# New orders of four engines' work within the attention step of a decoder layer

**Profiler page.** The page is one execution under the profiler, slowest core; times in us unless marked ns, Lnnn a source line. Parts: engine busy times, 40 slices in busy tenths (PEclk is TensorE's granted clock), DMA queues, the critical chain, the costliest instruction groups (busy, mean ns, idle before and its releaser), DMA issues.

```text
span 435.6 us, 16168 instructions
## 1 busy us (share of the span) xinstructions
PE 413.4 (95%) x5545; PEld 307.3 (71%) x5546; DVE 319.0 (73%) x790; ACT 300.4 (69%) x683; POOL 280.9 (64%) x471
## 2 busy tenths in 40 slices
PE   8889999999999999999999989879999899999996
PEld 5545655555556556555565556669999899999996
DVE  7568999899998899999999988495344445544444
ACT  7858888778888788788888876442223466666651
POOL 7656768768778677687877845227777554444451
PEclk9999999999999999999999999999999999999999
DMA  5343443544445445454443349942222354540001
GB/s 100 50 85 46 62 66 51 78 53 53 84 64 76 87 64 98 67 73 72 49 59 44 45 61 175 286 102 69 93 86 81 94 137 134 138 112 31 28 31 50
DMA packets 180195, 35.21 MB, mean 81 GB/s; under 512 B 145491, under 2 KB 177622, under 8 KB 180128
## 3 DMA queue, kind: packets, MB, share of 16 engines
q1 hardware_dynamic: 170096, 24.54, 35.5%
q0 software_dynamic: 2816, 6.10, 4.0%
q10 hardware_dynamic: 7216, 3.69, 3.1%
HBM read 20.86 MB, written 15.67 MB: 84 GB/s over the span
## 4 chain that ended last, share of the span: by engine, by line
PE 64%; DMA 14%; SPq 8%; issue 4%; DVE 3%; ACT 3%; POOL 2%; POOLq 0%; DVEq 0%; ACTq 0%
PE psum L816 20%; PE psum L875 10%; DMA attention_out<-on_s 10%; PE psum L628 8%; PE psum L619 8%; SPq L195 8%; PE psum L640 5%; DMA orow<-attention_out 4%; PE psum L650 3%; PE psum L734 2%; ACT oT_s L974 1%; PE psum L607 1%; PE psum L722 1%; PE psum L911 1%; PE psum L695 1%
## 5 line engine op out<-in xcount | busy, mean ns | idle before, releaser
L1386 DVE TENSOR_TENSOR gT<-gT,psum 128x384 f32<-128x384 f32 x66 | 36.6, 554 | 69.5 <-ACT gT L1107 39.6
L1107 ACT ACTIVATE gT<-psum 128x384 f32<-128x384 f32 x70 | 34.0, 487 | 46.8 <-PE psum L816 39.0
L580 POOL DMA_INDIRECT out<-yrow,token x38 | 37.0, 973 | 39.9 <-DVE yrow L1519 35.4
L478 POOL TENSOR_TENSOR k_s<-pT,hmask_sb 128x1024 f32<-128x1024 f32 x32 | 60.9, 1902 | 1.5 <-ACT pT L1023 1.4
L875 PE MATMUL psum<-wdn_sb,gT 128*128 (+1 forms) x420 | 58.3, 275 | 0.0
L816 PE MATMUL psum<-fhT,wtile 128*128 128x128 f32 x456 | 57.1, 275 | 0.0
L816 PEld LDWEIGHTS psum<-fhT,wtile 128*128 128x128 f32 x456 | 53.9, 192 | 0.0
L875 PEld LDWEIGHTS psum<-wdn_sb,gT 128*128 128x128 f32 x420 | 52.5, 192 | 0.6 <-issue 0.4
L444 POOL TENSOR_SCALAR xn_s<-rows_all,mv 128x128 f32<-128x128 f32 x30 | 18.2, 607 | 51.8 <-DVE mv L1194 38.3
L816 PE MATMUL psum<-hT_all,wup_sb 128*128 128x128 f32 x384 | 48.4, 276 | 1.4 <-ACT gT L1107 1.4
L968 ACT COPY prT_x<-psum 128x512 f32<-128x512 f32 x62 | 33.4, 588 | 20.9 <-PE psum L628 20.7
(11 more groups left out here) (183 smaller groups left out, 872.6 us busy)
## 6 DMA issues: line engine op xcount, KB each, us to landing
ring<-sorted_rows SPq DMA_DIRECT2D x30, 130.0 KB
sorted_rows<-nowhere_row SPq DMA_DIRECT2D x38, 65.0 KB, 2.3
wup_sb<-in_wup SPq DMA_DIRECT2D x7, 352.0 KB, 10.6
ring<-in_ctxv SPq DMA_DIRECT2D x64, 32.0 KB, 3.4
attention_out<-on_s SPq DMA_DIRECT2D x62, 32.0 KB, 2.7
orow<-attention_out SPq DMA_DIRECT2D x31, 64.0 KB
sorted_rows<-nowhere_row SPq DMA_DIRECT2D x3, 650.0 KB, 10.4
cross_keys<-in_ctxk ACTq DMA_DIRECT2D x14, 128.0 KB, 3.0
```

The costliest lines, as they stand in the source:

```text
L478: nc.gpsimd.tensor_tensor(k_s[:], pT[:].rearrange("p (b k) -> p b k", b=NB).unsqueeze(2).broadcast_to([P, NB, HG, S]), hmask_sb[:, 0:HG].u ...
L580: pool.indirect_dma_start(out=out, out_offset=bass.IndirectOffsetOnAxis(ap=token[p][:, 0:1], axis=0), in_=yrow[p][:, :], in_offset=None, b ...
L1386: nc.vector.tensor_tensor(g, g, ps_up[p][:, 0:CH * P], ALU.mult).then_inc(sem("f_g"), 1)
```

**Starting point.**

| What | Value |
| --- | --- |
| Measured time, 3 runs | 435.7 us median (434.63 to 440.07) |
| The profiled execution's own time | 437.64 us |
| Its span in the profile | 435.6 us |
| PE (TensorE) busy | 413.4 us (95%) |
| DVE (VectorE) busy | 319.0 us (73%) |
| ACT (ScalarE) busy | 300.4 us (69%) |
| POOL (GpSimd) busy | 280.9 us (64%) |
| Granted TensorE clock | 9 tenths or more in all 40 slices |

**Computes.**

```python
# _L0_attn_ref(x, Wv, bv, Wo, bo), H = 16 heads of DK = 8
p = jnp.einsum('bsd,ed->bse', x, Wv) + bv
p = p.reshape(b, s, h, dk).transpose(0, 2, 1, 3)
q = k = v = p
scores = jnp.einsum('bhqd,bhkd->bhqk', q, k) / math.sqrt(dk)
attn = jax.nn.softmax(scores, axis=-1)
out = jnp.einsum('bhqk,bhkd->bhqd', attn, v)
out = out.reshape(b, s, h * dk)
return jnp.einsum('bsd,ed->bse', out, Wo) + bo
...
# the layer; _layernorm has no weights, xattn has no projections
x = x + _L0_attn_ref(_layernorm(x, axis=-1), L0_attn_Wv, L0_attn_bv, L0_attn_Wo, L0_attn_bo)
x = x + _L0_xattn_ref(_layernorm(x, axis=-1), ctx_1024, ctx_1024)
x = x + _L0_ffn_ref(_layernorm(x, axis=-1), ...)
```

**Change tried.** Within a step, the operations of GpSimd, TensorE, ScalarE and VectorE are put in new orders; each stays in the step where it was. GpSimd makes the keys `k_s` after the normalised rows, the root and the cross residual. TensorE turns the cross output back ahead of the query, and turns `orow` ahead of `xn_p`. ScalarE evicts the values behind `prT_s` and the cross output at the step's end. VectorE takes sums and means first and the residual ahead of `normalise("s")`. The scale of the cross softmax is picked by the unit's parity in place of the step's, which is the same buffer.

```diff
--- before.py
+++ after.py
@@ -467,10 +467,20 @@
                 if live("norm") or live("st_x"):
                     pool.wait_ge(sem("px_ve"), px_turn(t))
                     nc.gpsimd.tensor_tensor(rs[i][:, 1:3], ve[:, 1:3], mhalf[:], ALU.pow).then_inc(sem("px_rs"), 1)
-                if t == 1:
+                if live("norm") or live("st_x"):
                     pool.wait_ge(sem("px_rs"), px_turn(t))
                     pool.wait_ge(sem("px_mean"), px_turn(t))
+                if live("norm"):
                     normed("p", t, u["norm"], xn["p"][:], "p_xT")
+                if live("q"):
+                    if u["q"] >= 2:
+                        pool.wait_ge(sem("x_exp"), G * (u["q"] - 1))
+                    pool.wait_ge(sem("s_ve"), at(u["q"]))
+                    nc.gpsimd.tensor_tensor(rs[i][:, 0:1], ve[:, 0:1], mhalf[:, 0:1], ALU.pow).then_inc(sem("s_rs"), 1)
+                if live("on_x"):
+                    pool.wait_ge(sem("x_on"), at(u["on_x"]))
+                    nc.gpsimd.tensor_tensor(x_all[:, u["on_x"], :], x_all[:, u["on_x"], :],
+                                            on["x"][:].rearrange("p a c d -> p (a c d)"), ALU.add).then_inc(sem("x_x"), 1)
                 if live("proj"):
                     pool.wait_ge(sem("p_pT"), at(u["proj"]))
                     if u["proj"] >= 1:
@@ -478,20 +488,6 @@
                     nc.gpsimd.tensor_tensor(
                         k_s[:], pT[:].rearrange("p (b k) -> p b k", b=NB).unsqueeze(2).broadcast_to([P, NB, HG, S]),
                         hmask_sb[:, 0:HG].unsqueeze(1).unsqueeze(3).broadcast_to([P, NB, HG, S]), ALU.mult).then_inc(sem("s_khd"), 1)
-                if live("norm") or live("st_x"):
-                    pool.wait_ge(sem("px_rs"), px_turn(t))
-                    pool.wait_ge(sem("px_mean"), px_turn(t))
-                if live("norm") and t != 1:
-                    normed("p", t, u["norm"], xn["p"][:], "p_xT")
-                if live("on_x"):
-                    pool.wait_ge(sem("x_on"), at(u["on_x"]))
-                    nc.gpsimd.tensor_tensor(x_all[:, u["on_x"], :], x_all[:, u["on_x"], :],
-                                            on["x"][:].rearrange("p a c d -> p (a c d)"), ALU.add).then_inc(sem("x_x"), 1)
-                if live("q"):
-                    if u["q"] >= 2:
-                        pool.wait_ge(sem("x_exp"), G * (u["q"] - 1))
-                    pool.wait_ge(sem("s_ve"), at(u["q"]))
-                    nc.gpsimd.tensor_tensor(rs[i][:, 0:1], ve[:, 0:1], mhalf[:, 0:1], ALU.pow).then_inc(sem("s_rs"), 1)
                 if live("st_x"):
                     normed("x", t, u["st_x"], h_all[:, u["st_x"], :], None)
                 if t == 2:
@@ -724,6 +720,8 @@
             def body(t, u, live):
                 if t == LAG["q"]:
                     keep_clock(2, bank[3])
+                if live("on_x"):
+                    turn_back("x", u["on_x"])
                 if live("q"):
                     query(u["q"])
                 if live("proj"):
@@ -746,8 +744,6 @@
                     nc.tensor.matmul(ps_bias, bvrows_sb[:], wo_sb[:], start=True, stop=True).then_inc(sem("bias"), 1)
                 if t in (1, 2, 3):
                     keep_clock(1 if t == 1 else 4, bank[3])
-                if live("on_x"):
-                    turn_back("x", u["on_x"])
                 if live("q"):
                     cross_scores(u["q"])
                 if live("soft_s"):
@@ -759,14 +755,14 @@
                     pe.wait_ge(sem("p_v"), at(u["soft_s"]))
                     weigh("s", u["soft_s"], 0, v_s[u["soft_s"] % 2][:])
                     weigh("s", u["soft_s"], 1, v_s[u["soft_s"] % 2][:])
+                if live("out"):
+                    turn_output(u["out"])
                 if live("xT"):
                     pe.wait_ge(sem("p_xn"), at(u["xT"]))
                     if u["xT"] >= 1:
                         pe.wait_ge(sem("p_v"), u["xT"])
                         pe.wait_ge(sem("p_pT"), u["xT"])
                     nc.tensor.transpose(ps_xT, xn["p"][:], id_sb[:]).then_inc(sem("p_xT"), 1)
-                if live("out"):
-                    turn_output(u["out"])
                 if t == FIRST_HT:
                     pe.wait_ge(sem("s_prT"), G * U)
                     turn_rows(0)
@@ -954,12 +950,12 @@
             nc.scalar.activation(warm[:], mhalf[:, 0:1], ACT.Exp)
             act.wait_ge(sem("v_ones"), 4)
 
-            def exp(k, t, u, g):
+            def exp(k, u, g):
                 act.wait_ge(sem(f"{k}_sub"), G * u + g + 1)
                 if k == "x":
                     act.wait_ge(sem("s_rs"), at(u))
                 nc.scalar.activation(pr[k][:, g, :, :], pr[k][:, g, :, :], ACT.Exp,
-                                     scale=rs[t % 2][:, 0:1] if k == "x" else float(DK) ** -0.5).then_inc(sem(f"{k}_exp"), 1)
+                                     scale=rs[u % 2][:, 0:1] if k == "x" else float(DK) ** -0.5).then_inc(sem(f"{k}_exp"), 1)
 
             def turned(k, u, g):
                 act.wait_ge(sem(f"{k}_turn"), G * u + g + 1)
@@ -1022,8 +1018,12 @@
                         act.wait_ge(sem("s_sc"), u["proj"])
                     nc.scalar.activation(pT[:], ps_pT, ACT.Identity, bias=bv_sb[:, 0:1]).then_inc(sem("p_pT"), 1)
                 if live("soft_s"):
-                    exp("s", t, u["soft_s"], 0)
-                    exp("s", t, u["soft_s"], 1)
+                    exp("s", u["soft_s"], 0)
+                    exp("s", u["soft_s"], 1)
+                if live("soft_s"):
+                    turned("s", u["soft_s"], 0)
+                    turned("s", u["soft_s"], 1)
+                bulk_of_step(t)
                 if live("proj"):
                     if u["proj"] >= 2:
                         act.wait_ge(sem("s_pv"), G * (u["proj"] - 1))
@@ -1033,17 +1033,11 @@
                                               ps_v[rows, :].rearrange("p (b a d) -> p b a d", a=HP, b=NB))
                     last.then_inc(sem("p_v"), 1)
                 if live("soft_s"):
-                    turned("s", u["soft_s"], 0)
-                    turned("s", u["soft_s"], 1)
-                bulk_of_step(t)
-                if live("pv_x"):
-                    evicted("x", u["pv_x"])
-                if live("soft_s"):
                     evicted("s", u["soft_s"])
                 if live("out"):
                     output(u["out"])
                 if live("q"):
-                    exp("x", t, u["q"], 0)
+                    exp("x", u["q"], 0)
                 if live("xT"):
                     act.wait_ge(sem("p_xT"), at(u["xT"]))
                     if u["xT"] >= 1:
@@ -1059,7 +1053,9 @@
                 if t == 2:
                     nc.scalar.copy(kx_second, zero[:, 0:1].broadcast_to([P, CHUNK * NB * HG * S])).then_inc(sem("kx_zero1"), 1)
                 if live("q"):
-                    exp("x", t, u["q"], 1)
+                    exp("x", u["q"], 1)
+                if live("pv_x"):
+                    evicted("x", u["pv_x"])
 
             phase_a(body, last=LAST_FULL)
 
@@ -1084,8 +1080,8 @@
             turned_rows(2)
             evicted("x", U - 3)
             turned_rows(3)
-            exp("x", U + 2, U - 2, 0)
-            exp("x", U + 2, U - 2, 1)
+            exp("x", U - 2, 0)
+            exp("x", U - 2, 1)
             exp_last(0)
             turned("x", U - 2, 0)
             turned("x", U - 2, 1)
@@ -1238,38 +1234,42 @@
             X_LOADS = {0: ("l_x0", 16), 2: ("l_x1", 16), 4: ("l_x4", 16), **{n: (f"l_x{n}", 16 if n == RING else 32) for n in range(RING, U, 4)}}
 
             def body(t, u, live):
+                if live("norm"):
+                    if u["norm"] in X_LOADS:
+                        dve.wait_ge(sem(X_LOADS[u["norm"]][0]), X_LOADS[u["norm"]][1])
+                    moments("p", u["norm"])
                 if live("st_x"):
                     dve.wait_ge(sem("x_x"), at(u["st_x"]))
                     moments("x", u["st_x"])
                 if live("norm"):
-                    if u["norm"] in X_LOADS:
-                        dve.wait_ge(sem(X_LOADS[u["norm"]][0]), X_LOADS[u["norm"]][1])
-                    moments("p", u["norm"])
+                    mean_variance("p", t, u["norm"])
+                if live("st_x"):
+                    mean_variance("x", t, u["st_x"])
                 if live("out"):
                     invert("s", u["out"])
-                    normalise("s", u["out"])
                 if live("q"):
                     dve.wait_ge(sem("p_xb"), at(u["q"]))
                     dve.wait_ge(sem("s_wo"), at(u["q"]))
                     nc.vector.tensor_tensor(x_all[:, u["q"], :], ps_wo, x_all[:, u["q"], :], ALU.add).then_inc(sem("s_x"), 1)
-                if live("st_x"):
-                    mean_variance("x", t, u["st_x"])
+                if live("out"):
+                    normalise("s", u["out"])
                 if live("q"):
                     dve.wait_ge(sem("s_x"), at(u["q"]))
```

(7 more changed lines are left out.)

**Outcome.** Slower: a run takes 1.8% more time than it did.

The changed kernel took 445.06 us (median of 10 runs, 442.89 to 448.74), the kernel before 436.69 us (10 runs). The ratio of the two is 1.0177, with a 95% interval of 1.0133 to 1.022. The profiled execution of the changed kernel took 445.09 us, with a span of 443.0 us.

The account below looks back on a forecast made before the run. Attention steps were bounded by TensorE's order, with VectorE and the round trip through memory nearly level. Minus 6 to 9 us, given back by up to 0.28 us per load-held step and swallowed savings elsewhere: about nothing, 435 us, range 427 to 443.

Parts of the forecast that it names:

- TensorE's own order sets most steps, a round trip stands close behind: Attention steps, first 265 us: TensorE's gapless chain of 7.64 us ends most steps; storing, loading and transposing the rows follows closely.
- The new orders save 0.2 to 0.3 us a step, 6 to 9 us in all: TensorE, VectorE and ScalarE waits shrink in the attention steps: 0.2 to 0.3 us each, 6 to 9 us over 31.
- The trip gives that back, by up to 0.28 us in each step that the load holds, and by swallowing the savings in the others: Store and load of the attention rows: `on_s` ends 0.28 us later, savings become waiting for the load; net about nothing.
- A loop of 7.7 us where the load was in time and 8.1 us where it was not: Estimated length of load, transpose, turning back, reciprocal, residual, normalise and store: 7.7 us, or 8.1 us with a late load.
- the 447 us that were named for a loop of 8.1 us in every step: Strongest way to slower: later `on_s` holds all 31 steps, 0.35 us each, some 447 us; slower by over 2% had 0.15.
- `orow` ahead of `xn_p` (the next unit's normalised rows) on TensorE lets the wait hold up both: On TensorE, the `orow` transpose, waiting in 5 of 13 steps (2.2 us in all), now also delays the other transpose.
- The keys last on GpSimd cost nothing: On GpSimd the self-attention keys end later, but still before the scores want them: no cost.

**Why the prediction was wrong.**

The forecast was no change, 435 us, with a range of 427 to 443 us; the changed kernel took 445.06 us against 436.69 us of the kernel before, a ratio of 1.0177. The main cause is the one swap on VectorE that puts the residual, which waits for the projection, ahead of normalising the self-attention rows (`on_s`). It starts the store of these rows about 0.3 us later, and the next projection waits for them to be stored and loaded back (as `orow`). With this swap alone in the kernel before, it took 445.07 us (1.0181 times, interval 1.0107 to 1.0255). With the swap alone undone in the changed kernel, it took 438.26 us, and its ratio to the kernel before was 1.0035 (0.9996 to 1.0075). Most of the loss, 6.1 of 7.7 us in the profiled executions, lies in the first nine of the steps, where the later store also took longer.

Step by step:

- **TensorE's own order sets most steps, a round trip stands close behind.** Right on the whole for the kernel before: freed of the wait for the load, it went only from 437.7 to 432.36 us. But the step it was read from was a quiet one; from 140 to 165 us the chain that ended last ran only through SyncE's queue and the stores, because SyncE was still issuing other transfers when `on_s` was ready.
- **The new orders save 0.2 to 0.3 us a step, 6 to 9 us in all.** Right, and hidden. In copies where the output projection reads `on_s` directly and no longer waits for the load (which leaves out the reordering of heads and queries), the changed kernel took 424.18 us and the kernel before 432.36 us: 8.2 us, or 7.41 against 7.68 us a step. That the normalised rows of the cross query (`xn_s`) come sooner was put down to the swap too, and the swap is not what does it: over 20 to 258 us TensorE waited for them 2.9 us before, as much with the swap alone, and 0.4 us in the changed kernel with the swap undone.
- **The trip gives that back, by up to 0.28 us in each step that the load holds, and by swallowing the savings in the others.** This is the step that failed: the way was right, the size of the giving back was not. To come out at no change it had to be 6 to 9 us. Measured, what the wait for the load is worth rose from 437.7 - 432.36 = 5.3 us to 445.06 - 424.18 = 20.9 us, by 15.5 us. The count came from the kernel before, where 5 of 13 steps waited, but every saving on the engines and every delay of the store moves steps across that line: from 20 to 258 us, 27 of 29 steps waited after, 21.1 us in all, against 9 of 30 and 3.9 us. And the trip was given the length that it had before. The delay itself was about right: `on_s` starts 1.49 us behind the transpose of `orow` and not 1.17. But the five stores from 32 to 69 us then took 24.3 us from their issue to the issue of their loads, in place of 17.8 us. With the swap alone they took 24.5 us, and with the swap undone 18.1 us. The first nine steps grew from 7.86 to 8.54 us in the mean. The other 21 grew only from 7.82 to 7.90 us: there the forecast of about nothing held.
- **A loop of 7.7 us where the load was in time and 8.1 us where it was not.** No row shows where these two lengths come from. A quiet step after the change measured 7.55 us from store to store, and the first nine steps ran from 7.86 to 9.29 us. The mean of 8.09 us, and the 447 us that were named for a loop of 8.1 us in every step, come near to what was measured by chance: the early steps were well over it and the quiet ones well under. The mean step before was already 7.83 us against the quiet one of 7.64 us, a sign that late loads were part of the starting point.
- **`orow` ahead of `xn_p` (the next unit's normalised rows) on TensorE lets the wait hold up both.** No cost was found: with the two transposes put back the changed kernel took 447.01 us (445.0 to 451.5), not less. The other transpose is 0.11 us of the chain behind the load.
- **The keys last on GpSimd cost nothing.** Right in the trace: in one step the keys end at 194.85 + 1.90 = 196.75 us and the scores start at 197.16 us, and no wait of TensorE for the keys is among the listed ones.

The 15.5 us are the 8.2 us that the new orders save and the trip swallows, and the 7.4 us (445.06 less 437.7) by which the kernel got slower, to rounding. The same four times stand on both sides, so this is a way to share out the difference and no test of it.

The Trainium skill, page "DMA: Bandwidth & Descriptors", section "Rules for kernel authors", advises to issue a transfer early, compute, and wait late, so that its fixed cost overlaps. The runs here agree, and show the other side of it: the swap alone, which starts the store later and changes no other order, took the kernel to 445.07 us and its mean step from 7.83 to 8.11 us.

**What to carry to other kernels.**

Before an operation is moved ahead of another, ask which of the two starts a transfer that comes back to the same loop: here it paid to let the one that feeds the store go first (438.26 against 445.06 us). A wait for a load that shows up in a third of the steps is a sign that the loop through memory has little slack. A cheap test is a copy in which only the wait for the load is taken out, which told here what the new orders are worth (8.2 us) and what the wait costs (5.3 and 20.9 us). When such a trip sets most steps, shortening the engines' own work brings nothing: with all the new orders but the swap in, the kernel took 438.26 us. And a difference per step is read stretch by stretch before it is multiplied: 0.26 us in the mean was here 0.68 us in nine steps and 0.08 us in the others.

**What was not expected of the hardware.**

Long waits for a load also took TensorE's clock down, which the profiled execution of the kernel before doesn't show: its granted clock was 1.00 in each 10 us from 20 to 100 us. In the changed kernel's profiled execution TensorE sat idle for 1.74 us before the transpose of `orow` at 40.59 us, and again, for 1.88 us, before the one at 75.77 us. Behind each of them the granted clock fell towards the lower level, 1.2 GHz in place of 2.4. Busy time by 2 us stretches around both (PE, PEld, DVE, ACT, POOL, then the granted clock, the share of the DMA engines and GB/s):

```profile
40.00:42.00 2.00, 1.39 (x10) 0.93 (x14) 0.39 (x2) 1.05 (x4) 0.00 (x0) 1.00 0.19 44
42.00:44.00 2.00, 2.00 (x13) 0.92 (x6) 1.47 (x5) 0.88 (x2) 0.97 (x3) 0.57 0.12 9
44.00:46.00 2.00, 2.00 (x30) 1.67 (x31) 1.95 (x4) 1.44 (x3) 1.73 (x5) 0.58 0.48 38
46.00:48.00 2.00, 2.00 (x27) 0.83 (x18) 0.86 (x2) 1.42 (x4) 2.00 (x4) 1.00 0.48 31
...
74.00:76.00 2.00, 0.23 (x2) 0.23 (x3) 0.97 (x5) 0.36 (x1) 1.21 (x2) 1.00 0.61 135
76.00:78.00 2.00, 1.97 (x10) 0.99 (x12) 0.91 (x4) 1.86 (x5) 0.00 (x0) 0.60 0.14 37
78.00:80.00 2.00, 2.00 (x13) 0.91 (x6) 0.93 (x3) 0.06 (x1) 1.41 (x5) 0.54 0.29 25
```

The same groups of TensorE, on the timeline after, once at the lower clock and once at full clock; the turning of eight blocks takes 1.97 us in place of 1.09:

```profile
43.09 1.97 PE L624 MATMUL psum<-id_sb,pr_x 128*128 128x128 f32 x8
...
190.64 1.09 PE L624 MATMUL psum<-id_sb,pr_x 128*128 128x128 f32 x8
```

Not every wait did this: behind the 1.42 us before 58.39 us the clock stayed at 1.00. It makes the wait a little dearer, but it isn't the cause. The mean clock was 0.991 in the profiled execution after (445.09 us) and 0.996 in that of the kernel before with the swap alone (445.89 us), and one run of the changed kernel had a mean clock of 1.00 and took 442.89 us, still 6.2 us more than the kernel before. The Trainium skill, page "TensorE: Matmul & The Clock Gate", section "What's actually happening", says that the gate goes by "how busy the PE has been recently", with 1.2 and 2.4 GHz as its levels; the trace agrees, as both falls stand behind long waits.

The trip's own length varies too, and that carries most of the result. In the chain after, the store took 4.45 us from 33.92, 3.88 us from 60.83 and 4.30 us from 68.93 us, against 2.62 us from 199.17; before, its 62 landings are 2.5 us at least, 2.7 us in the median and 4.2 us at most. One thing in the queues goes with it. A transfer of 16 KB (0.02 MB) on an instruction queue (q8) falls into nearly every step. For the store issued at 33.26 us in the changed kernel (5.12 us up to its load) its row stands in the stretch 35.5 to 35.8 us, about 2.4 us behind the issue, and it is alike for the next three:

```profile
q8 instruction: 1, 0.02, 31.4%
```

Before, there is none from 32.5 to 35.8 us, and behind the next store (40.43, 3.32 us up to its load) it comes only from 43.0 us on. Where it comes earlier there, from 65.4 us behind the store issued at 63.44, that store is slow too, with 4.54 us. So a store moved by 0.3 us may meet the loading of instructions. That this holds it up is a guess and not shown: no run moved these transfers by themselves, and in the kernel before with the swap alone the store issued at 41.26 took 5.19 us up to its load though that queue moved nothing before 44.0 us. The Trainium skill, page "DMA: Bandwidth & Descriptors", section "Latency and other measured facts", gives 0.2 us for an access to memory on average and 2 us under high load, and calls it the main part of a transfer's fixed cost; a fuller memory isn't what the trace shows at the long stores: all this core's queues moved 28 GB/s from 33.2 to 38.4 us, and 44 GB/s from 190.3 to 193.6 us, where the store was a quick one. Other cores' traffic doesn't show in this trace.
